# Moving x_in's statistics, the cast of q and a scatter within the attention step

### Which function is being tuned?

```python
x = x + xattn(layernorm(x), ctx, ctx)      # x: 32 x 100 x 256, ctx: 32 x 361 x 256, 16 heads of 16
x = x + ffn(layernorm(x))                  # 16 experts, top 2, capacity 500, 256 -> 1024 -> 256

def xattn(query, key, value):
    q, k, v = (heads(a @ W.T + b) for a, W, b in ...)
    attn = softmax(einsum('bqhd,bkhd->bhqk', q, k) / 4)
    return merge(einsum('bhqk,bkhd->bqhd', attn, v)) @ Wo.T + bo

def ffn(x):
    vals, idx = top_k(x @ router_w.T + router_b, 2)
    gates = softmax(vals)                  # set to 0 and rescaled where an expert is full
    packed = scatter(x, slot_of(idx))      # 16 x 500 rows of 256
    h = gelu(packed @ w1 + b1)
    return weighted_sum(gather(h @ w2 + b2), gates)
```

### What was edited?

On VectorE the statistics of x_in (mean and variance for its layer norm) are taken behind maximum 4 and no longer behind maximum 1, and the cast of q stands behind maximum 9 and no longer ahead of it. On GpSimd the scatter of an earlier batch's rows stands in front of the normalization of x_in, which waits for those statistics, and no longer behind it. The instructions themselves are the same.

```diff
--- before.py
+++ after.py
@@ -464,14 +464,6 @@
                     nc.gpsimd.tensor_tensor(dst, dst, rstd_in[:, 1:2].to_broadcast([TOK, D]), ALU.mult).then_inc(S[event], 1)
 
                 def step(st):
-                    if st.has("prepare"):
-                        inv_std(st, "prepare", mv, rstd, "mv1")
-                        b = st.buf("prepare")
-                        st.after("xnt_ps", "project")
-                        normalized(xn[b][:], x_in[b][:], mv[b], rstd[b], "xn")
-                        st.after_dma(s_x_in, "prepare", 16)
-                        nc.gpsimd.tensor_tensor(x1[:, bass.ds(st.row("prepare"), 1), :].rearrange("p o d -> p (o d)"), x_in[b][:], out_bias[:],
-                                                ALU.add).then_inc(S["resid"], 1)
                     if st.has("gate"):
                         b = st.buf("gate")
                         st.after("xn2b", "gate")
@@ -485,6 +477,14 @@
                             nc.gpsimd.indirect_dma_start(
                                 packed, bass.IndirectOffsetOnAxis(ap=scatter_row[b][:, k:k + 1].bitcast(U32), axis=0),
                                 xn2[b][:, k, :], None).then_inc(s_scatter[b], 16)
+                    if st.has("prepare"):
+                        inv_std(st, "prepare", mv, rstd, "mv1")
+                        b = st.buf("prepare")
+                        st.after("xnt_ps", "project")
+                        normalized(xn[b][:], x_in[b][:], mv[b], rstd[b], "xn")
+                        st.after_dma(s_x_in, "prepare", 16)
+                        nc.gpsimd.tensor_tensor(x1[:, bass.ds(st.row("prepare"), 1), :].rearrange("p o d -> p (o d)"), x_in[b][:], out_bias[:],
+                                                ALU.add).then_inc(S["resid"], 1)
                     if st.has("project"):
                         b = st.buf("project")
                         st.after("q_h", "project")
@@ -724,20 +724,20 @@
                 def step(st):
                     peak(st, 0)
                     peak(st, 1)
-                    stats_in(st)
                     peak(st, 2)
                     peak(st, 3)
                     peak(st, 4)
+                    stats_in(st)
                     peak(st, 5)
                     peak(st, 6)
                     choose(st)
                     peak(st, 7)
                     peak(st, 8)
+                    peak(st, 9)
                     if st.has("project"):
                         b = st.buf("project")
                         st.after("q_t", "project")
                         nc.vector.tensor_copy(q_hl[b][:, 0], q_t[b][:]).then_inc(S["q_h"], 1)
-                    peak(st, 9)
                     if st.has("output"):
 
                         b = st.buf("output")
```

### What does the profiler show before the change?

The page is one execution under the profiler, slowest core; times in us unless marked ns, Lnnn a source line. Parts: engine busy times, 40 slices in busy tenths (PEclk is TensorE's granted clock), DMA queues, the critical chain, the costliest instruction groups (busy, mean ns, idle before and its releaser), DMA issues. The chain is left out here.

```text
span 1087.8 us, 24845 instructions
## 1 busy us (share of the span) xinstructions
PE 936.0 (86%) x8740; PEld 833.4 (77%) x8740; DVE 641.9 (59%) x1663; ACT 595.0 (55%) x1346; POOL 552.5 (51%) x641
## 2 busy tenths in 40 slices
PE   2535689999999999999979882499999999999993
PEld 1535578888888888888868761398999998999992
DVE  3223357777777777767756753265765665665741
ACT  1403457767677677676756550255555555555551
POOL 4722336667676676666663335204543344543345
PEclk9757889999999999999998995699999999999997
DMA  4455455566566565665673310525565455565433
GB/s 151 138 159 142 130 153 158 142 157 159 135 158 149 147 160 137 158 155 138 159 189 93 82 29 27 141 98 125 140 158 141 120 144 142 141 158 136 120 63 38
DMA packets 126286, 143.30 MB, mean 132 GB/s; under 512 B 45523, under 2 KB 103815, under 8 KB 126244
## 3 DMA queue, kind: packets, MB, share of 16 engines
q1 hardware_dynamic: 91036, 119.02, 40.5%
q0 software_dynamic: 31168, 15.48, 9.1%
q10 hardware_dynamic: 4040, 8.26, 2.1%
HBM read 60.24 MB, written 26.84 MB: 80 GB/s over the span
## 5 line engine op out<-in xcount | busy, mean ns | idle before, releaser
L649 DVE TENSOR_REDUCE neg_max<-peak_ps 100x1 f32<-100x362 f32 x512 | 264.4, 529 | 194.5 <-PE peak_ps L860 188.9
L536 ACT ACTIVATE probs<-score_ps 120x400 f32<-120x400 f32 (+1 forms) x384 | 194.5, 509 | 111.3 <-PE score_ps L840 107.4
L860 PE MATMUL peak_ps<-k_all,q_stack 96*100 96x362 f32 x512 | 188.2, 375 | 23.6 <-DMA k_all<-k_all 16.8
L840 PE MATMUL score_ps<-q_stack,k_all 128*120 128x200 f32 (+1 forms) x768 | 158.2, 289 | 35.0 <-DMA q_stack<-neg_max_t 33.7
L1243 ACT ACTIVATE hidden<-hid_ps,b_sb 128x500 f32<-128x500 f32 x128 | 86.7, 678 | 158.9 <-PE hid_ps L1182 144.7
L840 PEld LDWEIGHTS score_ps<-q_stack,k_all 128*120 128x120 f32 (+1 forms) x768 | 124.3, 188 | 59.3 <-issue 32.1
L1340 POOL DMA_INDIRECT out_x<-rows_out,token x64 | 144.2, 2254 | 29.0 <-issue 29.0
L860 PEld LDWEIGHTS peak_ps<-k_all,q_stack 96*100 96x100 f32 x512 | 89.0, 176 | 31.9 <-DMA k_all<-k_all 17.5
L1335 POOL TENSOR_TENSOR token_f<-spare,tags 125x4 f32<-125x4 f32 x16 | 10.4, 652 | 196.2 <-ACT rows_out L1233 191.8
L1302 DVE TENSOR_TENSOR hid_l<-hidden,hid_h 128x500 fp32r<-128x500 f32 x128 | 86.3, 675 | 36.3 <-ACT hid_h L1245 35.1
L883 PE MATMUL pv_ps<-probs,v_ones 120*32 120x100 f32 (+1 forms) x3072 | 94.9, 257 | 0.0
(11 more groups left out here) (145 smaller groups left out, 2100.5 us busy)
## 6 DMA issues: line engine op xcount, KB each, us to landing
x_all<-in_w SPq DMA_DIRECT2D x16, 1024.0 KB, 6.1
w_raw<-in_w SPq DMA_DIRECT2D x16, 1024.0 KB, 5.4
q_stack<-q_hl SPq DMA_DIRECT2D x256, 50.0 KB, 2.7
ctx_in<-in_ctx_t SPq DMA_DIRECT2D x32, 362.0 KB, 5.2
k_all<-k_h SPq DMA_DIRECT2D x128, 90.5 KB, 2.5
k_all<-k_l SPq DMA_DIRECT2D x128, 90.5 KB, 2.1
k_all<-k_all SPq DMA_DIRECT2D x64, 181.0 KB, 2.6
packed<-zeros ACTq DMA_DIRECT2D x8, 1007.8 KB
```

The lines of the kernel that those rows point to most:

```text
L536: nc.scalar.activation(probs[u % RING][0:n, :], score_ps[u % 2][0:n, 0:4 * TOK], ACT.Exp).then_inc(S[f"exp{u}"], 1)
L649: nc.vector.tensor_reduce(neg_max[b][:, h:h + 1], peak_bank(b, h + (h > 1))[0:TOK, 0:KEYS_EVEN], AXIS_X, ALU.max, negate=True).then_inc(S[ ...
L840: last = mm(score_ps[u % 2][0:n, at:at + 2 * TOK], k_stack[b][:, p, t, k0:k0 + n], q_stack[b][:, p, t, :, :].rearrange("p e t -> p (e t)") ...
L860: mm(peak_bank(b, h + (h > 1))[0:TOK, 0:KEYS_EVEN], q_stack[b][0:PART_ROWS, p, t, e, :], k_stack[b][0:PART_ROWS, p, t, :], start=True, sto ...
```

### How long did it take before?

| what | value |
| --- | --- |
| median of 3 runs | 1087.52 us (1085.76 to 1093.68) |
| profiled execution, its own time | 1089.6 us |
| span of the profile | 1087.8 us |
| TensorE matmul busy | 936.0 us (86%) |
| VectorE busy | 641.9 us (59%) |
| ScalarE busy | 595.0 us (55%) |
| GpSimd busy | 552.5 us (51%) |
| VectorE, 512 maxima of scores (L649) | 264.4 us, 529 ns each |
| GpSimd, 64 scatters to `packed` (L485) | 66.1 us, 1033 ns each |

### What was expected?

TensorE was taken to set the attention stage's pace, its matmuls busy 97.57 of 100 us. Nothing removed or added on its path, 0 us times 32 steps, gave 1087 us, 8 times in 10 between 1083 and 1092 us.

### Did it help?

Change in run time: +3.5%.

The changed kernel takes 1129.56 us (median of 6 runs, 1127.10 to 1131.71) against 1092.53 us for the kernel before in the same comparisons: a ratio of 1.0346, 95% interval 1.0305 to 1.0386. It is slower by some 37 us; forecast was no change.

The account below looks back on a forecast made before the run.

Parts of the forecast that it names:

- the sum stays, the scatter fills the time until the later statistics arrive: GpSimd: x_in's normalization plus scatter, 411.45 to 418.26 us, keep their total when reordered; statistics arrive about 414.7 us.
- What moves meets slack: Attention stage: moved work on VectorE and GpSimd falls into idle time, adding 0 us to TensorE's path.
- cast and maximum 9 only trade places: VectorE's run from maximum 8 to the slot counts: only these two swap, so TensorE's wait for counts is unaffected.
- the later statistics cost nothing: VectorE: 0.7 us of statistics delay maximum 5 perhaps 0.2 us, swallowed by 0.84 us idle before maximum 8.
- the stacks, from which TensorE takes its score products, would be in time: GpSimd's subtraction behind the cast ends some 0.4 us later; stacks it feeds are wanted over half a step later.
- The 8.3 and 9.6 us: TensorE's waits on VectorE in 360 us: 8.3 on maxima, 9.6 on slot counts, together some 0.8 us a step.
- The way to slower that the prediction named: The cast's 0.4 us reaches TensorE every step, through stacks or late output-row normalization: 32 x 0.4 = 13 us.

### Why was the prediction wrong?

Forecast were 1087 us and no change; measured were 1129.56 us against 1092.53, a ratio of 1.0346. The main cause is a drain. GpSimd drains between the small operations of x_in's normalization; a drain holds its next operation back. In the kernel before these stood ahead of the scatter; now they stand right behind it, and the drain waits until the scatter's transfer has landed (the last update of its semaphore in the trace). The second operation starts 2.0 to 2.2 us after the second scatter's recorded end, which is that of its instruction on GpSimd, in most steps, and 0.21 to 0.22 us after the landing in 18 of 19, where GpSimd's next operation used to start 0.3 to 0.5 us after the recorded end. With semaphores in place of these drains, and all three moves kept, the kernel took 1099.63 us (ratio 1.0068); one drain added behind the scatter of the unchanged kernel made it 1126.42 us (ratio 1.0347).

- The step that failed is the one on GpSimd's time: for normalization and scatter together "the sum stays, the scatter fills the time until the later statistics arrive". The sum was taken from an order in which nothing behind the scatter waited for it. What stands behind an asynchronous operation belongs to its price, and here that was a drain, entered as 0 us.
- "What moves meets slack" failed with it. The prediction looked for the path from late results to TensorE and found none. The loss took a path without data: VectorE's operations on two tiles in SBUF stood still when GpSimd had started a tensor operation ahead of them. VectorE's product of `chosen` and `places`, which counts the positions of the rows, took 0.19 us before and now up to 4.4 us, until GpSimd's three subtractions (for q, ctx and k) were through; the maxima behind it, for which TensorE waits, came late. The maxima themselves, which read PSUM, kept their 529 ns. In the kernel before, the product had started 0.01 to 0.03 us ahead of GpSimd's subtraction for ctx in 23 steps running, a lead that the trace showed and the prediction did not weigh. The Trainium skill has this on the page "SBUF — State Buffer", section "SBUF: two separate sides": a VectorE operation with two inputs in SBUF and a GpSimd operation that reads SBUF share a pair of ports, and whichever starts first has it for the whole instruction. The trace agrees with 0.19 us for the product that came first and 1.65 us for one that came 0.14 us after the subtraction for ctx; it goes beyond that where the product came 0.11 us after the subtraction for q and was held through three instructions, 4.33 us.
- With GpSimd made to wait until the product was done, the changed kernel took 1107.05 us, 22 us less than without. So the held product is the larger part of what the late GpSimd costs here; with the drain added in the old order the product was mostly free and other operations of VectorE were held. Which operation pays depends on where GpSimd lands.
- TensorE's price has two parts. Between 200 and 560 us, 24.3 us of the 35.2 lost are idle time, and 10.9 us are slower matmuls: at the end of a wait of 2.36 us the granted clock fell to 0.50, which is 1.2 GHz of 2.4, and stayed there for 6.8 us. That was the longest time; the clock fell in five of the eight steps in which the product was held for 3.8 to 4.4 us, for some 20 us together. The prediction had no term for the clock, as it saw no idle time. The page "TensorE: Matmul & The Clock Gate" of the Trainium skill says in its Part 1 that the clock follows how busy the engine has been; the trace agrees, with a clock of 1.00 between 200 and 560 us in the three kernels that lost less than 20 us.
- That "cast and maximum 9 only trade places" was nearly right. The cast had filled the time until TensorE's product 9 was there; in the new order VectorE waits for that product, and the product of `chosen` and `places` starts 2.65 us after maximum 8 where it started 2.48 us after. That is more than its lead of 0.03 us. With the cast moved alone TensorE waited 7.3 us for VectorE's slot counts in 360 us where it had waited 4.0, the product of `chosen` and `places` was held for 1.65 us in every step, and the kernel took 1096.14 us (ratio 1.0041).
- That the later statistics cost nothing held as far as the runs can tell: scatter and statistics moved together gave 1.0291, the scatter alone 1.0292, each to about 0.6%. But the reason was not the one forecast: GpSimd was not busy with the scatter until they came, it stood in the drain. That the stacks, from which TensorE takes its score products, would be in time held too; TensorE's waits between 200 and 560 us show nothing for them.
- One reading was off. The 8.3 and 9.6 us that the prediction took for all of TensorE's waits on VectorE are those of its weight loads, which overlap the matmuls; the matmuls themselves waited 3.7 and 4.0 us. The forecast did not hang on this.
- The way to slower that the prediction named, 1100 us by the cast's 0.4 us in every step, has the size of what is left without the drains (1099.63 us), but that is chance, and it is not the mechanism of the loss: in that kernel TensorE waited for neither stacks nor output rows between 200 and 560 us, but 7.3 us for the counts and 7.2 us for the maxima.

### What carries over to other kernels?

When an asynchronous operation moves, look at what now stands behind it on its engine: here a drain made GpSimd wait for the landing, and semaphores between the dependent operations did not. On a path with no data dependence, check which operations of VectorE read two tiles in SBUF while GpSimd works, and by how much they come first; a lead of 0.03 us is not slack. Where TensorE is nearly full, price an idle time of some microseconds with the slower clock that can follow it.

### What did the runs show of the hardware?

- A drain of GpSimd behind an indirect scatter of 100 rows lasted until the scatter's transfer had landed, and the next operation started 0.21 to 0.23 us later. In the changed kernel the landing came 1.85 us past the scatter's recorded end, with the drain added in the old order 3.31 us (medians of 19 steps between 200 and 560 us); so the next operation came some 2.0 us past that end in the one and 3.5 us in the other, 4.6 at most. Why the transfer lands later in the old order stays open. With semaphores in place of the drains the power started 1.2 to 2.2 us ahead of the landing.
- VectorE's held operation did not get in between every two operations of GpSimd. Where it started during the subtraction for q, it was held through those for ctx and k as well (4.33 us); where it started during the one for ctx, it came through at the end of that one (1.6 us) and was not held by the one for k. The cause of this difference was not tried.
- A block of 1.65 us in every step went with a loss of 0.4%; in the changed kernel, with blocks of 3.8 to 4.4 us in 8 of 20 steps, it was 3.5%.
